# Shared expert of a mixture: rows and sums in on-chip memory instead of accumulating DMAs

### What is the reference?

```python
def _expert_ffn(x, w1, wg, w2):
    return jax.nn.silu(x @ w1) * (x @ wg) @ w2
output = _expert_ffn(x, Ws1, Wsg, Ws2)              # the shared expert, all tokens
gate_probas = jax.nn.softmax(x @ gate_w + gate_b, axis=-1)
_, topk_idxs = jax.lax.top_k(gate_probas + biases, 3)
topk_probas = jnp.take_along_axis(gate_probas, topk_idxs, axis=-1)
topk_probas = topk_probas / jnp.sum(topk_probas, axis=-1, keepdims=True)
for e in range(7):                                  # routed experts, three for each token
    w_e = jnp.sum(topk_probas * (topk_idxs == e), axis=-1)
    output = output + _expert_ffn(x, W1[e], Wg[e], W2[e]) * w_e[..., None]
return h + output
```

### Which lines change?

`phase_c` writes the transposed, normalised rows of each tile over that tile's attention output (`heads`, which is `keep["q"]`), where they stay. The shared steps take their high and low parts from there, without loads and transposes. SyncE loads the residual rows of a tile into the same place once both parts are taken; VectorE adds the product to them, and SyncE stores the sum to `out`. The accumulating stores are left for routed steps alone. The 48 scatters to `table` are issued in one stretch at step 4, directly from `plan`. Each of the three weight matrices of an expert waits for its own staging only, the splits of the first routed expert are spread over steps 10 to 12, and its successor's load is at step 12. The shared steps are all unrolled. The cut diff (declarations are left out):

```diff
@@ -885,9 +885,9 @@
 
     def load(self, sp, l, expert=None):
 
-        if not (isinstance(l, int) and l == 0):
-            sp.wait_ge(self.w_lo, l * MATS)
         for m in range(MATS):
+            if not (isinstance(l, int) and l == 0):
+                sp.wait_ge(self.w_lo, l * MATS + (m + 1 - MATS))
             src = self.t[("ws1", "wsg", "ws2")[m]] if expert is None else \
                 self.t[("w1", "wg", "w2")[m]][bass.ds(expert, 1), :, :, :].rearrange("a p c n -> p (a c) n")
             sp.dma_start(self.stage[:, m, :].rearrange("p (c n) -> p c n", c=DC), src).then_inc(self.landed[m], 16)
...
@@ -1011,7 +1010,7 @@
                     pe.wait_ge(xt_ok, m + 1)
                     if m >= 2:
                         pe.wait_ge(gate_ok, m - 1)
-                    products(pe, ps_g[u][:, 0:EXPERTS], [(xt[:, u, c * P:(c + 1) * P], gw[:, c, :]) for c in range(DC)]
+                    products(pe, ps_g[u][:, 0:EXPERTS], [(heads[:, m, c * P:(c + 1) * P], gw[:, c, :]) for c in range(DC)]
                              ).then_inc(gate, 1)
 
...
@@ -1032,9 +1031,7 @@
 
                 def out(m, u):
                     act.wait_ge(xt_ps, m + 1)
-                    if m >= 2:
-                        act.wait_ge(gate, m - 1)
-                    act.activation(xt[:, u, :], ps_x[u][:, :], ACT.Copy).then_inc(xt_ok, 1)
+                    act.activation(heads[:, m, :], ps_x[u][:, :], ACT.Copy).then_inc(xt_ok, 1)
 
                 def split(m, u):
...
@@ -1340,17 +1337,21 @@
         ps = lambda n: ctx.enter_context(nc.psum_tensor("e_" + n, [P, HID], F32))
         ps_g, ps_u, ps_x, ps_y, ps_h = ps("ps_g"), ps("ps_u"), ps("ps_x"), ps("ps_y"), ps("ps_h")
 
-        x, y, sg, hs = keep["q"][:, 0:2, :], keep["q"][:, 2:4, :], keep["q"][:, 4, :], keep["q"][:, 5, :]
+
+
+        room = keep["q"]
+        x, y = room[:, 0:2, :], room[:, 2:4, :]
+        sg = sb("sg", [P, HID], F32)
+        hs = sb("hs", [P, HID], F32)
         xh = sb("xh", [P, 2, D], F32R)
         xl = sb("xl", [P, 2, D], F32R)
         hh = sb("hh", [P, HID], F32R)
         hl = sb("hl", [P, HID], F32R)
         pairs = sb("pairs", [P, 4, 2], I32)
-        idx = sb("idx", [P, 2, TOPK], I32)
...
@@ -1367,26 +1368,26 @@
         held = sem("held")
         added = sem("added")
         y_free = sem("y_free")
-        idx_ok = sem("idx_ok")
-        sent = [[sem(f"sent{u}{k}") for k in range(TOPK)] for u in range(2)]
+        sent = [sem(f"sent{k}") for k in range(TOPK)]
 
...
         route = routing(nc, ctx, t, logits, plan)
         RUNS_KNOWN = 5
         SEND = 4
 
-        split_at = {TILES - 4: (0, 1), TILES - 3: (2,)}
+        split_at = {TILES - 6: (0,), TILES - 5: (1,), TILES - 4: (2,)}
 
         def steps(eng, body):
 
 
-            for start, end, first, last, unroll in ((0, TILES, 6, 4, 2), (TILES, N, 2, 4, 4)):
+            for start, end, first, last, unroll in ((0, TILES, TILES, 0, 1), (TILES, N, 2, 4, 4)):
                 count, rest = divmod(end - start - first - last, unroll)
                 assert rest == 0
                 for n in range(start, start + first):
                     body(Step.of(n))
-                with eng.Fori(0, count) as i:
-                    for u in range(unroll):
-                        body(Step(i * unroll + (start + first + u), i * unroll + (first + u), first + u, start > 0))
+                if count:
+                    with eng.Fori(0, count) as i:
+                        for u in range(unroll):
+                            body(Step(i * unroll + (start + first + u), i * unroll + (first + u), first + u, start > 0))
                 for n in range(end - last, end):
                     body(Step.of(n))
 
@@ -1409,20 +1410,39 @@
 
                 route["load"](sp)
 
+                def load_residual(m):
+                    sp.wait_ge(xl_ok, m + 1)
+                    if m >= 4:
+                        sp.wait_ge(r_in[m % 4], m // 4 * 16)
+                    sp.dma_start(room[:, m, :], t["out"][m * P:(m + 1) * P, :]).then_inc(r_in[m % 4], 16)
+
+                def store(m):
+                    sp.wait_ge(y_ok, m + 1)
+                    if m >= 4:
+                        sp.wait_ge(stored[m % 4], m // 4 * 16)
+                    sp.dma_start(t["out"][m * P:(m + 1) * P, :], room[:, m, :]).then_inc(stored[m % 4], 16)
+
+                load_residual(0)
+
                 def body(a):
+                    if a.known and a.n + 1 < TILES:
+                        load_residual(a.n + 1)
+                    if a.known and 2 <= a.n <= TILES:
+                        store(a.n - 2)
+                    if a.known and a.n == TILES:
+                        store(TILES - 1)
                     pair = a.near(3)
                     if pair and pair.routed:
                         if pair.known and pair.at == 0:
-                            for u in range(2):
-                                for k in range(TOPK):
-                                    sp.wait_ge(sent[u][k], TILES // 2 * 16)
+                            for k in range(TOPK):
+                                sp.wait_ge(sent[k], TILES * 16)
                         if not a.first and a.near(-1).routed:
-                            sp.wait_ge(added, a.n * 16)
+                            sp.wait_ge(added, a.at * 16)
                         load_pairs(pair)
                     if a.known and a.n == RUNS_KNOWN:
                         sp.wait_ge(route["steps"], ROUTED)
                         load_first(0)
-                    if a.known and a.n == TILES - 3:
+                    if a.known and a.n == TILES - 4:
                         load_first(1)
 
@@ -1449,63 +1469,51 @@
                 def add(a):
 
                     pool.wait_ge(y_ok, a.n + 1)
-                    if not a.first:
-                        pool.wait_ge(added, a.n * 16)
-                        pool.nop().then_inc(y_free, 1)
+                    if a.known and a.at == 0:
+                        for u in range(4):
+                            pool.wait_ge(stored[u], TILES // 4 * 16)
+                    else:
+                        pool.wait_ge(added, a.at * 16)
+                    pool.nop().then_inc(y_free, 1)
                     pool.nop().then_inc(held, 1)
-                    if a.routed:
-                        pool.indirect_dma_start(out=t["out"],
-                                                out_offset=bass.IndirectOffsetOnAxis(ap=pairs[:, a.r, 0:1], axis=0),
-                                                in_=y[:, a.u, :], in_offset=None, compute_op=ALU.add
-                                                ).then_inc(added, 16)
-                    else:
-                        pool.dma_start(t["out"][bass.ds(a.at * P, P), :], y[:, a.u, :], accum_op=ALU.add
-                                       ).then_inc(added, 16)
-
-                def send(tile, u):
-
-                    for k in range(TOPK):
-                        if not isinstance(tile, int) or tile >= 2:
-                            pool.wait_ge(sent[u][k], (tile - u) // 2 * 16)
-                    pool.tensor_copy(idx[:, u, :], plan["row"][:, :, bass.ds(tile, 1)].rearrange("p k a -> p (k a)")
-                                     ).then_inc(idx_ok, 1)
-                    pool.tensor_copy(sent_pair[:, u, :, 0:1], plan["pair"][:, :, bass.ds(tile, 1), 0:1]
-                                     .rearrange("p k a w -> p k (a w)")).then_inc(idx_ok, 1)
-                    pool.tensor_copy(sent_pair[:, u, :, 1:2].bitcast(F32),
-                                     plan["pair"][:, :, bass.ds(tile, 1), 1:2].bitcast(F32)
-                                     .rearrange("p k a w -> p k (a w)")).then_inc(idx_ok, 1)
-                    pool.wait_ge(idx_ok, tile * 3 + 3)
-                    pool.nop().then_inc(held, 1)
+                    pool.indirect_dma_start(out=t["out"],
+                                            out_offset=bass.IndirectOffsetOnAxis(ap=pairs[:, a.r, 0:1], axis=0),
+                                            in_=y[:, a.u, :], in_offset=None, compute_op=ALU.add).then_inc(added, 16)
+
+                def send(tile):
+
                     for k in range(TOPK):
                         pool.indirect_dma_start(
-                            out=t["table"], out_offset=bass.IndirectOffsetOnAxis(ap=idx[:, u, k:k + 1], axis=0),
-                            in_=sent_pair[:, u, k, :], in_offset=None).then_inc(sent[u][k], 16)
-
-                pool.nop().then_inc(y_free, 1)
+                            out=t["table"],
+                            out_offset=bass.IndirectOffsetOnAxis(ap=plan["row"][:, k, tile:tile + 1], axis=0),
+                            in_=plan["pair"][:, k, tile, :], in_offset=None).then_inc(sent[k], 16)
+
                 route["constants"](pool)
 
                 def body(a):
                     rows = a.near(2)
                     if rows and rows.routed:
-                        pool.wait_ge(x_ps, a.n + 1)
+                        if a.routed:
```

(63 more changed lines are left out.)

### Where does the old version spend its time?

The page is one execution under the profiler, slowest core; times in us unless marked ns, Lnnn a source line. Parts: engine busy times, 40 slices in busy tenths (PEclk is TensorE's granted clock), DMA queues, the critical chain, the costliest instruction groups (busy, mean ns, idle before and its releaser), DMA issues. The chain is left out here.

```text
span 1336.9 us, 20906 instructions
## 1 busy us (share of the span) xinstructions
PE 1209.8 (90%) x6200; PEld 855.2 (64%) x6201; DVE 581.8 (44%) x1282; ACT 553.5 (41%) x1002; POOL 405.9 (30%) x441
## 2 busy tenths in 40 slices
PE   4798999999999998969987868899999999899995
PEld 3475444444444437857875656688877888688884
DVE  3326777787787744444611325322232222322221
ACT  3463777677677662333211324222232222322221
POOL 7231243333333321110345621222322232232231
PEclk9755999999999998989998988999999999999997
DMA  4720111121121204322383466533344333533332
GB/s 149 19 64 24 42 48 43 39 51 47 33 56 40 64 1 166 111 87 48 47 135 41 28 153 220 138 54 62 58 100 93 63 56 54 141 57 53 63 58 29
DMA packets 66469, 94.77 MB, mean 71 GB/s; under 512 B 25367, under 2 KB 25623, under 8 KB 66277
## 3 DMA queue, kind: packets, MB, share of 16 engines
q1 hardware_dynamic: 47652, 56.59, 16.5%
q0 software_dynamic: 16448, 33.18, 15.8%
q10 hardware_dynamic: 2304, 4.20, 1.6%
HBM read 49.62 MB, written 27.37 MB: 58 GB/s over the span
## 5 line engine op out<-in xcount | busy, mean ns | idle before, releaser
L46 PE MATMUL e_ps_y<-W,e_hh 128*128 (+1 forms) x560 | 189.2, 420 | 21.6 <-DVE e_hl L1636 16.7
L46 PE MATMUL e_ps_g<-W,e_xh 128*128 (+1 forms) x560 | 185.6, 413 | 14.0 <-DVE W L901 10.7
L46 PE MATMUL e_ps_u<-W,e_xh 128*128 (+1 forms) x560 | 172.4, 389 | 0.0
L1445 POOL DMA_INDIRECT v<-xn,e_pairs x54 | 62.5, 1157 | 318.9 <-issue 240.9
L723 PEld LDWEIGHTS b_sc_t<-W 97*128 97x128 f32 x384 | 68.9, 191 | 137.6 <-ACT b_e L795 81.5
L723 PE MATMUL b_sc_t<-W 97*128 97x512 f32 (+3 forms) x384 | 146.1, 410 | 7.8 <-ACT b_e L795 4.4
L795 ACT ACTIVATE b_e<-b_sc_t 128x512 f32<-128x512 f32 (+3 forms) x256 | 119.6, 486 | 71.6 <-PE b_sc_t L723 69.0
L1636 DVE TENSOR_TENSOR e_hl<-e_ps_h,e_hh 128x512 fp32r<-128x512 f32 x70 | 48.4, 691 | 229.7 <-ACT e_hh L1599 229.7
L1631 DVE TENSOR_TENSOR v<-e_ps_u,v 128x512 f32<-128x512 f32 x70 | 48.3, 690 | 223.1 <-PE e_ps_u L46 223.0
L46 PEld LDWEIGHTS e_ps_y<-W,e_hh 128*128 128x128 f32 x560 | 105.8, 199 | 43.7 <-issue 24.1
L836 DVE CUSTOM_DVE_ANT_0 b_ring<-b_ring,mask_q 128x128 f32<-128x128 f32 (+3 forms) x256 | 119.0, 516 | 32.7 <-PE b_ring L703 31.6
(11 more groups left out here) (207 smaller groups left out, 1922.9 us busy)
## 6 DMA issues: line engine op xcount, KB each, us to landing
stage<-in_w SPq DMA_DIRECT2D x14, 1024.0 KB, 10.9
W<-W SPq DMA_DIRECT2D x128, 64.0 KB, 2.0
W<-b_lo SPq DMA_DIRECT2D x128, 64.0 KB, 2.0
stage<-in_wg SPq DMA_DIRECT2D x7, 1024.0 KB, 10.3
out<-c_h SPq DMA_DIRECT2D x16, 256.0 KB, 2.1
xn<-c_xn SPq DMA_DIRECT2D x16, 256.0 KB, 2.0
v<-xn ACTq DMA_DIRECT2D x16, 256.0 KB, 5.1
out<-v POOLq DMA_DIRECT2D x16, 256.0 KB, 8.1
```

Source lines behind the costliest of these rows:

```text
L46: last = pe.matmul(out, l, r, start=(i == 0), stop=(i == len(terms) - 1))
L1445: pool.indirect_dma_start(out=x[:, a.u, :], out_offset=None, in_=t["xn"], in_offset=bass.IndirectOffsetOnAxis(ap=pairs[:, a.r, 0:1], axis= ...
```

### What were the times without the change?

| | |
|---|---|
| time, median of 3 runs | 1330.86 us (1329.15 to 1332.67) |
| profiled execution, its own time | 1338.58 us |
| profiled execution, span | 1336.9 us |
| TensorE busy | 1209.8 us (90%) |
| VectorE busy | 581.8 us (44%) |
| ScalarE busy | 553.5 us (41%) |
| GpSimd busy | 405.9 us (30%) |
| DMA traffic | 94.77 MB, mean 71 GB/s |

### What happened to the run time?

The kernel now needs 3.2% less time.

The kernel with the change took 1288.67 us (median of 4 runs, 1286.77 to 1291.65) beside 1331.76 us before (4 runs, 1329.15 to 1333.09). The ratio is 0.9681, with a 95% interval of 0.9656 to 0.9706: faster by 43 us, where 1292 us was forecast.

The account below looks back on a forecast made before the run. TensorE was taken to set the pace when not made to wait, at 9.13 us a quiet shared step. Gains of 28 + 4 + 5.4 + 2 = 39 us gave 1292 us, range 1280 to 1308.

Parts of the forecast that it names:

- The stalls of steps 9 to 15: Shared steps: step 15's transpose starts 36.1 us late behind the accumulating stores' chain; 28 us expected back.
- The reason given for them: Shared steps: ScalarE waits 69.5 us for GpSimd's release of y, GpSimd 20.5 us for scatters before refilling copies.
- The residual rows behind three weight matrices: Shared steps, SyncE: residual rows queue behind step 5's weights; one of two reasons for expecting only 28 of 36.1 us.
- the way to a slower kernel: Shared steps: SyncE's residual loads and stores arrive late each step, VectorE stalls; 45 us lost, 1337 us; slower 0.03.
- The routing arithmetic beside one more VectorE addition: Shared steps, VectorE: routing shares it with one more addition; other reason for expecting only 28 of 36.1 us.
- The start: Before the first product: only the split and the end of the stage before remain; about 4 us gained.
- The transposes: 15 further shared steps: TensorE's transposes go, at 0.36 us each; 5.4 us gained.
- The routed steps: Routed part: second expert's split no longer waits on ScalarE, each weight matrix loads once its staging is free; about 2 us.

### Why the time came out near the forecast, and which step of it did not hold

The kernel has 16 shared steps (0 to 15) and 54 routed ones, of 128 rows each. The main cause of the gain is that the shared steps no longer wait for an accumulating store to land. Before, each sum left through an accumulating DMA on GpSimd, the next could be issued only when that had landed, and with two buffers ScalarE, then TensorE, stood behind it. While the 48 scatters were going out, beside 3 MB of weights at first, the landing took up to 16.6 us against a step of 9.13 us; later, with scatters alone, it took 9.7 to 13.2 us, and without scatters 4.1 us in the median. With nothing changed but the scatters (direct, no waits) and then eight buffers for the sums with no wait for landing, still accumulating and still on GpSimd, the kernel took 0.9749 of the time before, while the direct scatters alone gave 0.9952. Of the 37.4 us that steps 9 to 15 lost before, that kernel loses 5.1 us, all in step 9. Whether its eight buffers or the missing wait between stores did more was not separated; with both, no sum stood behind the store of the step before. The whole change, which gives each tile a place of its own and stores from there, gives 0.9681.

Point by point:

- **The stalls of steps 9 to 15**, forecast to give back 28 of 36.1 us: they gave 28.7 of 37.4 us in the profiles. The size held, with some luck: the 8.8 us that were left vary, and a kernel that differed only in its loads of weights from step 12 on lost 15 us, nearly all of it in step 9.
- **The reason given for them did not hold.** The forecast had ScalarE wait for GpSimd's release of the buffer, which is so, "and GpSimd in turn waits 20.5 us for scatters to land before it refills its copies". That second link was the step that failed. With the scatters' waits and copies taken away (and the shared steps unrolled), the time fell by 6.4 us (0.9952), because GpSimd then stood waiting for its own store to land: ScalarE still waited 52.1 us where it was 69.5, 13.41 and 14.99 us of it in two successive sums. The row of 20.5 us was real waiting, but it ran while that store was landing, and removing it uncovered the landing. The forecast's size didn't suffer from the error, since the change took away both waits.
- **The residual rows behind three weight matrices**, named as the remaining loss: SyncE issued 3 MB from 659.8 us on and the rows of tile 7 right behind, at 661.4 us; VectorE could take them up at 689.75 us, 28 us later, TensorE waited 6.25 us, and with the slower clock after it step 9 lasted 8.8 us over the pace. With one matrix issued in each of steps 5 to 7 those rows landed in 14.8 us, step 9 was back at 8.63 us, step 11 lost 3.9 us instead, and the kernel took 0.9603 of the time before. That is 10 us less by the ratios, whose intervals nearly meet, and 4.6 us less by the steps of the two profiles. The same mechanism was named as the way to a slower kernel; it struck once and not in each step.
- **The routing arithmetic beside one more VectorE addition**: step 2 takes 10.45 us against 10.50 before, so that it kept there the 0.48 us that a step otherwise gains. It cost nothing else.
- **The start**, forecast 4 us: 4.35 us at the first product, 3.6 at the transposes of the first step's product. One pair of profiles is worth little here: those transposes came at 607.4 to 611.4 us in four profiles with the new start and at 610.8 to 613.9 us in four with the old one.
- **The transposes**, forecast 5.4 us from the 0.36 us between two starts: a step went from 9.12 to 8.64 us, 0.48 us, and steps 1 to 14 gave 6.7 us. The pair of products behind a transpose took 0.55 us to the next start where other pairs took 0.46, which one difference of starts leaves out.
- **The routed steps**, forecast 2 us: 10.4 us in the profiles, the term that was mis-sized. With the wait for all three matrices put back 6.3 us of it were gone by the profile, and two more profiles that kept one wait for each matrix had these steps within 0.4 us of the changed kernel's, though the times (0.9716, 0.9673 to 0.9759) don't settle it. 1.6 us come in step 17 (15.22 against 13.65 us), where TensorE waits 2.69 us for the split weights instead of 4.51 us; that ScalarE no longer has a shared sum ahead of the split is read from the code and was not tried. The rest, 2.6 us, lies in step 53 and stays open: with all scatters in one stretch and the sums as before, that step was as much shorter.

The sum came to 39 us where the medians moved by 43 us and the profiles by 51.9 us. In the profiles the routed steps gave 8.4 us more than forecast, the transposes 1.3 us more, and the end of the kernel, which had no term, 2.6 us. The medians moved less than these terms add up to, so part of the nearness is luck.

The scatters' half of the change matters for another reason than the one forecast. With the store's half alone (sums on VectorE, plain stores by SyncE, scatters as they were), the shared steps were fast, but the last scatter left GpSimd at 762.9 us and the first gathered tile was 26.16 us late: 0.9822. In one stretch without waits the last left at 703.5 us. The reverse, all scatters in one stretch while the sums still went through GpSimd, gave nothing (1.0010): GpSimd was then taken for about 61 us and the sums stood behind it. The scatters' half gives 6.4 us alone (none in one stretch), the store's half about 24 us, and the two together 43 us.

The Trainium skill ("DMA: Bandwidth & Descriptors", section "Issuing engines are not separate DMA queues") says that DMAs "will ultimately run on the same 16 DMA engines and interleave with each other, regardless of the engine that started them". That fits the traces: SyncE's plain stores of the changed kernel landed in up to 29.9 us, no sooner than GpSimd's before (16.6 us). They also stood behind 3 MB on SyncE's own queue, which these traces don't tell apart from sharing the engines. The move helped since no shared step waits for them. The same page ("Rules for kernel authors") asks for a wait between accumulating DMAs of the same bytes; the shared tiles have rows of their own, so there none was owed. The kernel with eight buffers left it out and went from 0.9952 to 0.9749.

### What carries over to other kernels?

When an engine waits for a buffer, follow the release through every wait of the engine that gives it, and ask what the next one is when the longest is gone; here removing a wait of 20.5 us gave 6 us, and removing the one behind it, with more buffers, a further 27 us. A wait for a transfer's landing must be priced at the landing time under the traffic of that stretch, not at that of a quiet one (4.1 us against up to 20.8 us for the same 256 KB). An order on one queue is a dependency too (28.3 us to landing behind 3 MB, 14.8 us behind 1 MB): keep small loads that a step needs from standing behind large ones that are needed later. To issue them ahead of all three matrices was not tried here.

### What did the runs show of the hardware?

A scatter of 128 pairs of 8 bytes moves 1 KB and yet landed in 8.4 us in the median before and in 10.3 us in the changed kernel, and 48 of them together with 3 MB of weights filled the DMA engines: in 660:700 us of the changed kernel their busy share was 0.92 and 0.97 at 141 and 123 GB/s. In 720:740 us, without scatters, a share of 0.68 moved 216 GB/s. GpSimd itself issued one such scatter every 1.27 us, also where it waited for earlier ones between groups of three. An accumulating store of 256 KB landed in 9.7 to 13.2 us beside scatters alone, at a DMA share of 0.30 to 0.50, and in 7.4 us beside 3 MB of weights.

TensorE's clock made the stall longer than its wait: the 6.25 us before 691.14 us cost 8.8 us. Windows of the changed kernel around it (start and end, length, busy us and instructions of TensorE's matmuls, its weight loads, VectorE, ScalarE and GpSimd, granted clock, DMA share, GB/s; the share is the time of packets over that of the 16 engines and can exceed 1) show the granted clock full before the wait, 0.50 (1.2 of 2.4 GHz) behind it for some 5 us, then full again:

```profile
680.00:685.00 5.00, 4.90 (x22) 3.71 (x20) 0.00 (x0) 1.19 (x3) 3.78 (x5) 1.00 1.36 182
685.00:691.10 6.10, 0.00 (x0) 0.00 (x0) 1.34 (x3) 0.00 (x0) 4.58 (x6) 0.85 1.01 134
691.10:694.00 2.90, 2.85 (x7) 2.31 (x8) 1.14 (x2) 0.00 (x0) 2.28 (x3) 0.50 1.17 59
694.00:696.00 2.00, 2.00 (x7) 1.52 (x6) 0.00 (x0) 0.00 (x0) 1.39 (x3) 0.50 0.84 86
696.00:700.00 4.00, 4.00 (x21) 3.34 (x20) 1.38 (x2) 0.95 (x2) 3.08 (x4) 0.99 0.34 98
```
